# Four-layer conditioned network: the second matrix of layer 1 carries its rows' scales and is split into a high and a low part

### Which function is being tuned?

```python
def _L1_ffn_ref(x, W_in, b_in, W_out, b_out):
    W_in_sim = quantize_w8_per(W_in, axis=0)
    W_out_sim = quantize_w8_per(W_out, axis=1)     # one scale for each row (hidden feature)
    x_sim = quantize_a16(x)
    hidden = gelu(x_sim @ W_in_sim + b_in)
    hidden_sim = quantize_a16(hidden)              # one scale for the whole tensor
    return hidden_sim @ W_out_sim + b_out
```

### Which lines change?

The rows' scales go from the tiles to the matrix. `w_out`'s integers are multiplied by them and the result is split into `w_outH` and `w_outL`, once, on ScalarE in the Laplacian stage and on GpSimd in the first reduction; the clearing of semaphores that stood there moves to the end of the hidden products. A tile of the output stage then has three passes (rounding; `gH` with MAGIC taken off, ScalarE; `gL`, VectorE), and three products for each half of the output features instead of two. GpSimd keeps the residual sum alone. The buffer `o1` is cut in two to make room.

```diff
@@ placement
-    place(nc, m, "w_out", [P, KF1, D], F32R, w + 4 * KB)
+    place(nc, m, "w_outH", [P, KF1, D], F32R, w + 4 * KB)
+    place(nc, m, "w_outL", [P, KF1, D], F32R, W + 163 * KB)
@@ Laplacian stage, ScalarE
             act.wait_ge(sem.wout_m, 1)
-            nc.scalar.activation(m.w_out[:], m.st2[:], ACT.Identity, bias=m.nmagic[:]).then_inc(sem.wout_q, 1)
-            segments(act, [5, NC], body)
+            nc.scalar.activation(m.st2[:], m.st2[:], ACT.Identity, bias=m.nmagic[:]).then_inc(sem.wout_q, 1)
+            body(5, 5)
             act.wait_ge(sem.wout_q, 1)
+            act.wait_ge(sem.w1_dve, 6)
+            for j in range(KF1):
+                last = nc.scalar.activation(m.st2[:, j], m.st2[:, j], ACT.Copy, scale=s1[:, WOUT_A][:, j:j + 1])
+            last.then_inc(sem.wout_q, 1)
+            body(6, 6)
+            act.wait_ge(sem.wout_q, 2)
+            nc.scalar.copy(m.w_outH[:], m.st2[:]).then_inc(sem.wout_q, 1)
+            body(7, 7)
+            act.wait_ge(sem.wout_q, 3)
@@ first reduction, GpSimd
-            release(nc, sem, L0_SEMS + ["x_loaded"])
+            pool.tensor_tensor(m.w_outL[:], m.st2[:], m.w_outH[:].bitcast(F32), ALU.subtract).then_inc(sem.wout_low, 1)
+            pool.wait_ge(sem.wout_low, 1)
@@ hidden products, GpSimd, at its end
+            release(nc, sem, L0_SEMS + ["x_loaded"])
@@ output stage, TensorE
-                    if k in POOL_LOWS:
-                        pe.wait_ge(sem.g_low_pool, c * len(POOL_LOWS) + POOL_LOWS.index(k) + 1)
-                    else:
-                        pe.wait_ge(sem.g_low, c * len(DVE_LOWS) + DVE_LOWS.index(k) + 1)
+                    pe.wait_ge(sem.g_low, t + 1)
                     for h in range(KD):
-                        for n, g in enumerate((m.gH, m.gL)):
-                            last = nc.tensor.matmul(ps_o1[:, c % 2, h], m.w_out[:, k, ts(h, P)], g[:, k % GS],
-                                                    start=k == 0 and n == 0, stop=k == KF1 - 1 and n == 1)
+                        last = products(nc, ps_o1[:, c % 2, h], [w[:, k, ts(h, P)] for w in w_out],
+                                        (m.gH[:, k % GS], m.gL[:, k % GS]), k == 0, k == KF1 - 1)
@@ output stage, ScalarE
-                    act.wait_ge(sem.g_scaled, t + 1)
+                    (waits for the tile's rounding: g_round_odd or g_round)
-                    nc.scalar.activation(m.gH[:, k % GS], m.hid[:, t], ACT.Identity).then_inc(sem.g_high, 1)
+                    nc.scalar.activation(m.gH[:, k % GS], m.hid[:, t], ACT.Identity, bias=m.nmagic[:]).then_inc(sem.g_high, 1)
@@ output stage, VectorE
-                    scaled(c, k)
-                    if k - 1 in DVE_LOWS:
-                        low1(dve, t - 1, k - 1, rep >= 1 or k - 1 >= GS, sem.g_low)
+                    dve.wait_ge(sem.g_high, t + 1)
+                    if rep >= 1 or k >= GS:
+                        dve.wait_ge(sem.g_mm1, t - GS + 1)
+                    t = apart(dve, t)
+                    nc.vector.scalar_tensor_tensor(m.gL[:, k % GS], m.hid[:, t], MAGIC, m.gH[:, k % GS].bitcast(F32),
+                                                   ALU.subtract, ALU.subtract).then_inc(sem.g_low, 1)
@@ output stage, GpSimd
-            def output(c, rep):
-                for k in POOL_LOWS:
-                    low1(pool, c * KF1 + k, k, rep >= 1 or k >= GS, sem.g_low_pool)
-                    if rep >= 1 and k == 3:
-                        result(c - 1, rep - 1)
-            segments(pool, [0, 1, NC], output)
-            result(NC - 1, NC - 1)
+            for c in range(NC):
+                result(c, c)
```

More of the change, by code:

```diff
@@ L952, in output_and_layer2 @@
     place(nc, m, "gL", [P, GS, CH], F32R, W + 149 * KB)
-    place(nc, m, "o1", [P, 2, KD, CH], F32, W + 159 * KB)
+    place(nc, m, "o1a", [P, KD, CH], F32, W + 128 * KB)
+    place(nc, m, "o1b", [P, KD, CH], F32, W + 159 * KB)
+    o1 = (m.o1a, m.o1b)
+    w_out = (m.w_outH, m.w_outL)
     w1, w2 = (m.f2w1H, m.f2w1L), (m.f2w2H, m.f2w2L)
@@ L957, in h2F @@
         return (m.h2Fa, m.h2Fb)[j // 2 % 2][:, j % 2]
[L959 to L967, removed]
     with nc.psum_tensor("l2_tok", [P, CH], F32) as ps_tok, nc.psum_tensor("l2_turn", [P, CH], F32) as ps_turn, \
@@ L1077, in result @@
                         act.wait_ge(sem.x2_sum, 2 * c - 3 + h)
-                    nc.scalar.activation(m.o1[:, c % 2, h], ps_o1[:, c % 2, h], ACT.Identity, bias=bias(m, "b_out", h),
+                    nc.scalar.activation(o1[rep % 2][:, h], ps_o1[:, c % 2, h], ACT.Identity, bias=bias(m, "b_out", h),
                                          scale=s1[:, ISH]).then_inc(sem.o1_act, 1)
@@ L1087, in output @@
                         act.wait_ge(sem.g_mm1, t - GS + 1)
-                    act.wait_ge(sem.g_scaled, t + 1)
+                    if k % 2:
+                        act.wait_ge(sem.g_round_odd, c * (KF1 // 2) + k // 2 + 1)
+                    else:
+                        act.wait_ge(sem.g_round, c * (KF1 // 2) + k // 2 + 1)
                     t = apart(act, t)
-                    nc.scalar.activation(m.gH[:, k % GS], m.hid[:, t], ACT.Identity).then_inc(sem.g_high, 1)
+                    nc.scalar.activation(m.gH[:, k % GS], m.hid[:, t], ACT.Identity, bias=m.nmagic[:]).then_inc(sem.g_high, 1)
                     if rep >= 1 and k == 2:
@@ L1108, in body @@
             def body(c, rep):
+                if rep == 0:
+                    act.wait_ge(sem.x2_sum, 2 * (NC - 1))
                 for j in range(KF1):
@@ L1130, in odd @@
                 nc.vector.tensor_scalar(m.hid[:, t], m.hid[:, t], s1[:, SH], MAGIC, ALU.mult, ALU.add).then_inc(sem.g_round_odd, 1)
[L1132 to L1139, removed]
             def output(c, rep):
@@ L1221, in result @@
                     x = m.X[:, h, ds(at, CH)]
-                    pool.tensor_tensor(x, x, m.o1[:, c % 2, h], ALU.add).then_inc(sem.x2_sum, 1)
-            def output(c, rep):
-                for k in POOL_LOWS:
-                    low1(pool, c * KF1 + k, k, rep >= 1 or k >= GS, sem.g_low_pool)
-                    if rep >= 1 and k == 3:
-                        result(c - 1, rep - 1)
-            segments(pool, [0, 1, NC], output)
-            result(NC - 1, NC - 1)
+                    pool.tensor_tensor(x, x, o1[rep % 2][:, h], ALU.add).then_inc(sem.x2_sum, 1)
+            for c in range(NC):
+                result(c, c)
             pool.wait_ge(sem.w2_low, 2)
@@ L2106 @@
 L1_SEMS = """raw_loaded du_c_pool w1_loaded l1_const lap du_a lap_mm win_q win_t win_m win_mm du_u us_edge du_d du_c w1_scale wout_m
-wout_q w1_dve w1_rec us_mid du_b du_done du_max q_done hid_act hid_mm q_int q_high q_dve hid_max g_round g_mm1
-x2_sum o1_act g_scaled g_high g_low g_low_pool g_round_odd""".split()
+wout_q wout_low w1_dve w1_rec us_mid du_b du_done du_max q_done hid_act hid_mm q_int q_high q_dve hid_max g_round g_mm1
+x2_sum o1_act g_high g_low g_round_odd""".split()
 L2_SEMS = """tok2_mm xs_copied tok2_act y2_added turn2_mm y2_low h2a_act h2a_mm w2_low x3_sum h2a_low o2_mm
```

### What did one profiled run look like?

The page is one execution under the profiler, slowest core; times in us unless marked ns, Lnnn a source line. Parts: engine busy times, 40 slices in busy tenths (PEclk is TensorE's granted clock), DMA queues, the critical chain, the costliest instruction groups (busy, mean ns, idle before and its releaser), DMA issues. The chain is left out here.

```text
span 1351.9 us, 22457 instructions
## 1 busy us (share of the span) xinstructions
PE 1176.7 (87%) x6584; PEld 858.2 (63%) x6585; DVE 768.8 (57%) x1490; ACT 706.3 (52%) x1385; POOL 472.5 (35%) x515
## 2 busy tenths in 40 slices
PE   4999995464977679999998999999999579999995
PEld 3533331121444447877886777777777479999995
DVE  3715457786988986434332234343342679777773
ACT  2444443763976654543353434455344378777763
POOL 2200000783337666000001133222343247766764
PEclk9999998777988889999998999999999889999998
DMA  6000000100001223223204001101133984555543
GB/s 211 1 0 0 0 0 1 62 0 0 0 4 59 63 62 125 63 70 102 76 0 86 1 33 48 37 13 45 47 104 109 270 282 80 88 92 83 89 68 40
DMA packets 79345, 85.07 MB, mean 63 GB/s; under 512 B 15404, under 2 KB 72228, under 8 KB 79140
## 3 DMA queue, kind: packets, MB, share of 16 engines
q1 hardware_dynamic: 56610, 52.08, 14.0%
q0 software_dynamic: 16608, 27.08, 9.8%
q10 hardware_dynamic: 6050, 4.99, 1.2%
HBM read 52.79 MB, written 31.33 MB: 62 GB/s over the span
## 5 line engine op out<-in xcount | busy, mean ns | idle before, releaser
L1933 POOL DMA_INDIRECT out<-eo,zw x78 | 137.6, 1764 | 51.9 <-DVE eo L2083 39.2
L74 PE MATMUL ex_h<-zxH,w1c 128*128 128x256 f32 x624 | 122.8, 290 | 3.4 <-DVE w1c L2051 1.9
L1511 PE MATMUL l_e<-w2F,h3a 128*64 128x256 f32 x1024 | 115.8, 381 | 0.5 <-issue 0.5
L74 PE MATMUL ex_o<-ewHL,exH 128*128 x624 | 114.0, 283 | 0.0
L74 PEld LDWEIGHTS ex_h<-zxH,w1c 128*128 128x128 f32 x624 | 100.7, 193 | 5.2 <-DVE w1c L2051 3.3
L1834 POOL COPY w2F<-we 128x512 f32 x64 | 38.4, 616 | 179.5 <-PE l_e L1511 167.5
L74 PEld LDWEIGHTS ex_o<-ewHL,exH 128*128 128x128 f32 x624 | 97.3, 192 | 0.0
L1115 ACT ACTIVATE h2H__4216<-l_h,biases 128x512 fp32r<-128x512 f32 x64 | 44.2, 690 | 100.2 <-PE l_h L74 95.2
L1005 PE MATMUL l_h<-gH,w_out 128*128 128x512 f32 x128 | 62.1, 485 | 39.0 <-POOL gL L967 34.2
L1511 PEld LDWEIGHTS l_e<-w2F,h3a 128*64 128x64 f32 x1024 | 71.8, 137 | 37.8 <-issue 2.4
L422 PE MATMUL l_h<-Y,cnw 128*128 128x512 f32 x192 | 89.4, 609 | 2.6 <-PEq L196 2.6
(11 more groups left out here) (324 smaller groups left out, 3230.9 us busy)
## 6 DMA issues: line engine op xcount, KB each, us to landing
cw<-in_c_w SPq DMA_DIRECT2D x64, 256.0 KB, 3.0
zr<-z_rows SPq DMA_DIRECT2D x78, 129.0 KB, 2.7
z_rows<-pad SPq DMA_DIRECT2D x32, 258.0 KB, 5.9
ew<-in_ew POOLq DMA_DIRECT2D x12, 512.0 KB, 10.5
X<-in_xT SPq DMA_DIRECT2D x8, 512.0 KB, 9.1
out<-xt ACTq DMA_DIRECT2D x8, 512.0 KB
cw<-in_c_wT SPq DMA_DIRECT2D x8, 256.0 KB, 7.1
raw_w<-in_f_w SPq DMA_DIRECT2D x2, 1024.0 KB, 6.9
```

The costliest lines, as they stand in the source:

```text
L74: last = nc.tensor.matmul(out, weights[a], data[b], start=start and n == 0, stop=stop and n == len(PARTS) - 1)
L1511: last = nc.tensor.matmul(ps_e[ts(b % 2, SEQ), q % 2, 0:D], m.h3a[:, k, ts(b, SEQ)], w2[q % 2][:, k, columns(b)], start=k == 0, stop=k == ...
L1933: pool.indirect_dma_start(out, bass.IndirectOffsetOnAxis(ap=m.zw[:, p % KEPT, half, 1:2].bitcast(I32), axis=0), m.eo[:, t % RING], None, c ...
```

### How fast was the old version?

| what | us |
|---|---|
| profiled execution, its own time | 1353.7 |
| its span | 1351.9 |
| granted clock of TensorE, mean of the span | 0.944 |
| granted clock, 391 to 516 us | 0.86 |
| TensorE busy, 391 to 516 us | 89.47 |
| VectorE busy, same stretch | 105.75 |
| of it the scaled pass, L1138, x62, mean 855 ns | 52.4 |
| of it the odd tiles' rounding, L1130, x30, mean 997 ns | 29.9 |
| ScalarE busy, same stretch | 74.68 |
| of it the even tiles' rounding, L1070, x30, mean 803 ns | 24.1 |
| GpSimd busy, same stretch | 80.72 |

### Did it help?

Change in run time: -1.5%.

The changed kernel takes 1339.52 us (median of 4 runs, 1337.75 to 1341.86) against 1360.79 us for the kernel before on the same chip (4 runs): a ratio of 0.9849, with a 95% interval of 0.9835 to 0.9864, or 21.3 us less.

The account below looks back on a forecast made before the run. Passes on engines sharing SBUF traffic, not TensorE, were taken to bound layer 1's output stage; afterwards TensorE would. 90 + 2.5 + 5.5 + 2.5 = 100.5 us replaces 121.8, 21 less; about 2 come back, net 19: 1341 us, range 1333 to 1351.

Parts of the forecast that it names:

- The stage isn't bound by TensorE: Layer 1's output stage: TensorE sat idle 39.0 us ahead of the gH products, 34.2 of them until GpSimd's gL.
- Two engines share SBUF traffic: Layer 1's output stage: each tile is a ring of passes over two engines that share SBUF traffic.
- What was removed: Layer 1's output stage: VectorE's scaled pass, 52.4 us in all, and every gL of GpSimd go.
- TensorE becomes the limit at 1.41 us a tile: Output stage: six products 0.235 us apart at full clock, 1.41 us a tile, 90 us for 64 tiles; TensorE's gaps close.
- the slow start, layer 2's part and the stalls: Output stage: 2.5 us for slow first products, 5.5 for layer 2's first matrices and transposes, 2.5 for small stalls.
- ScalarE's new pass: Output stage: gH on ScalarE about 0.65 us a tile; with half a rounding pass and its results share, 1.2 us.
- Back come about 2 us ahead of it: Laplacian stage: 5.6 us of new ScalarE passes over the second matrix, mostly in idle time, cost about 2 us.
- The subtraction on GpSimd in place of the clearing of semaphores: Short reduction block: the low part's subtraction, about 5 us, replaces the clearing of semaphores, taken as even.
- the granted clock falls in the gaps: Output stage: TensorE's granted clock falls in its gaps; layer 2, just as dense, held 1.00 over 184 us.
- The rival in which TensorE stays at the low clock: Output stage: 384 products 0.43 us apart take 165 us, 43 more; kernel 1403 us; slower by over 0.3% got 0.04.

### Why was the prediction right?

Forecast: 1341 us, in a range of 1333 to 1351, by the output stage of layer 1 losing 21 us and about 2 us coming back ahead of it. Measured: 1339.52 us against 1360.79 us before. The main cause: VectorE and GpSimd paced this stage as a pair whose passes shut each other out of SBUF. The change took VectorE's scaled pass away and moved GpSimd's part of the low parts (gL), 40 passes of at least 1.27 us, to VectorE, where a gL alone takes 0.68. With both and no third product the kernel took 1325.89 us against 1355.65, 29.8 us less; the third product gave back about 9 us (the stage takes 98.6 us with it and 89.6 without), and about 21 remain.

- "The stage isn't bound by TensorE": right. A third product added to the old kernel, 128 more products on 256, changed it from 1355.65 to 1356.50 us.
- Two engines share SBUF traffic: right, and it was read only from passes of 480 ns that took up to 1.5 us elsewhere. In the old kernel, of VectorE's 30 rounding passes in this stage the 15 that started together with a GpSimd pass or inside one took 1.49 to 1.57 us, and the other 15 took 0.47 to 0.48. With the low parts all on VectorE and nothing else changed, the kernel took 1338.01 us against 1355.65; with 40 unused subtractions put on GpSimd in that kernel it rose to 1369.38 against 1358.11. The Trainium skill, in "SBUF — State Buffer", section "Who interferes with whom", has VectorE share a port pair with GpSimd as an exclusive lock, for its instructions with two SBUF inputs (against a GpSimd instruction that reads SBUF) and for its copies and scalar operations in two-port modes: "Whoever issues first gets the shared pair for the whole instruction". The traces agree: a VectorE pass of 0.68 us that started 0.12 us into a GpSimd pass took 1.53 us and ended after it; where another pair started in the same way and VectorE kept its 0.68 us, the GpSimd pass took 1.70.
- What was removed was named as one thing, the scaled pass of VectorE (52.4 us) and GpSimd's gL, without a share for each. The runs give the shares: gL off GpSimd alone 17.6 us, the scaled pass out alone 15.0, both 29.8. They nearly add up. How much of GpSimd's part was its longer passes in the chain from gH to the products, beside the sharing, wasn't taken apart.
- TensorE becomes the limit at 1.41 us a tile: right. In the changed kernel TensorE was busy for 94.67 of 100 us, and with the third product left out the stage fell from 98.6 to 89.6 us. The products follow every 0.227 us, 1.36 us a tile, 87 us for 64 tiles where 90 were forecast. From the first gH to the end of the last product, the stretch that the forecast took from 121.8 to 100.5 us, the kernel before took 121.9 us (391.0 to 512.8) and the changed one 100.2 (391.1 to 491.3). So all that isn't products took 13 us, where the slow start, layer 2's part and the stalls had been put at 10.5. Two misses of about 3 us cancel, and that the sum came out within 0.3 us is in part luck.
- ScalarE's new pass was set too short. A gH pass that takes MAGIC off was put at 0.65 us and takes 0.720, against 0.625 without it. It cost little, because ScalarE was busy for 77.46 of 100 us, 1.21 us a tile where 1.2 was forecast, and waited for products (8.6 us). The Trainium skill, "ScalarE: Activation LUTs", section "What ACT_TABLE_LOAD costs", gives about 93 ns for each operand that is a pointer to one value a partition. The traces agree nearly: 625 ns with none, 720 with the bias, 805 with bias and scale.
- "Back come about 2 us ahead of it": this term was wrong. From the Laplacian stage's first product to the reduction's first step it took 76.5 us before (240.43 to 316.91) and 75.4 after (240.85 to 316.21). Five profiles without the new passes lie between 75.3 and 76.6 us and the two with them at 75.4 and 75.8, so they cost nothing that can be seen. ScalarE had idle time for them: it was busy for 49.30 of 77 us before and for 53.79 of 75 after. The subtraction on GpSimd in place of the clearing of semaphores was indeed even: the hidden products' first VectorE pass started 5.0 us after the reduction began, before (316.91 to 321.92) and after (316.21 to 321.25). With nothing coming back, the gain was 21.3 us where 19 were forecast.
- That the granted clock falls in the gaps was right as a reading (0.86 before, 0.98 after), but it isn't where the gain came from: the old kernel with a third product had 0.95 and was no faster, the changed one with two products had 0.90 and was the fastest of all. Where TensorE is the limit, as in the changed kernel, a lower clock would cost time; no run took the clock away there. The rival in which TensorE stays at the low clock with six products a tile, 0.43 us apart, and the kernel takes 1403 us didn't come: in the changed kernel products were 0.43 us apart only until 395.3 us, and 0.23 after that.

### What carries over to other kernels?

Don't count VectorE's and GpSimd's passes that read SBUF as work side by side: a pass moved to GpSimd "to relieve VectorE" can slow the chain even if nobody waits for it. Here moving 40 passes of 0.7 us back to VectorE made the kernel 17.6 us faster. Adding up the full lengths on both engines would be too much, though: 40 unused GpSimd passes of 1.39 us on average cost 28 us, about half their length. The sign to look for is one line whose mean is far above its length alone (855 ns against 480). And when a pass can be traded for a product, price the product by the distance between two starts, and then try the kernel without the trade's price: here it was about 9 us of the 30 won.

### What wasn't expected of the hardware

A tiny VectorE instruction can wait for GpSimd too. In the first reduction of the changed kernel the scalar operations on 128x1 take 0.15 to 0.16 us beside GpSimd's subtraction, but the one on 128x8 ends only when that does (318.57 + 2.14 = 320.71 us, 316.19 + 4.49 = 320.68). In the changed kernel with two products, which has the same reduction, it took 2.13 us.

```profile
316.19 4.49 POOL L850 TENSOR_TENSOR w_outL<-st,w_outH 128x2048 fp32r<-128x2048 f32 x1 [5.05 <-ACTq L845]
...
318.38 0.16 DVE L633 RECIPROCAL s<-s 128x1 f32<-128x1 f32 x1
318.57 2.14 DVE L637 TENSOR_SCALAR s<-s 128x8 f32<-128x8 f32 x1
```

Before the change, with no GpSimd pass beside it, the same instruction took 0.23 us:

```profile
319.27 0.23 DVE L636 TENSOR_SCALAR s<-s 128x8 f32<-128x8 f32 x1
```

And the subtraction of 2048 columns took 4.49 us where four gL of 512 columns take at least 4 x 1.27 = 5.1 us. The Trainium skill, "GPSIMD Engine Reference", section "3.1 Elementwise — side-by-side cycle accounting", gives 4497 ns for an addition of two inputs of 2048 fp32 columns, which the subtraction's 4.49 us bears out.
